# Reordering VectorE, ScalarE and GpSimd in the fourth step of a fused macaron layer

## What was changed

Nothing is computed differently. VectorE, ahead of the loop: V of chunk 3 is evicted and ev2(0) runs in front of the second statistics of chunk 4, st1(8) in front of all three, and q1(8) moves into the first turn of the loop, behind mask(3) and ev1(7). There it takes the place of st2(5), which goes behind gn(3). ScalarE: the centering of chunk 8 (xc1) in front of tn(4). GpSimd: sm1(8) and the bias add b2(1) in front of sm2(4), and in the first turn smG(3) in front of sm2(5).

```diff
         q2(1)
+        st1(8)
+        evV(3)
+        ev2(0)
         st2(4)
-        st1(8)
-        ev2(0)
-        evV(3)
-        q1(8)
         for i in range(STEADY, NC):
             mask(i - 1)
             if i + 3 < NC:
                 ev1(i + 3)
-            if i + 1 < NC:
+            if i == STEADY:
+                q1(8)
+            elif i + 1 < NC:
                 st2(i + 1)
             if i >= LATE - 1:
                 evO(i - 2)
             if i < F2_IN + 3:
                 ev2(i - 3)
             gn(i - 1)
+            if i == STEADY:
+                st2(i + 1)
...
         evG(3)
+        xc1(8)
         tn(4)
-        xc1(8)
...
+        sm1(8)
+        b2(1)
         sm2(4)
-        sm1(8)
         b1(8)
-        b2(1)
         xd1(8)
         for i in range(STEADY, NC):
-            if i + 1 < NC:
+            if i == STEADY:
+                smG(i - 1)
                 sm2(i + 1)
-            smG(i - 1)
+            else:
+                if i + 1 < NC:
+                    sm2(i + 1)
+                smG(i - 1)
```

## What the kernel has to compute

```python
x = x + 0.5 * ffn(layernorm(x), weight, bias)
x = x + attn(layernorm(x), Wq, Wk, Wv, W_G, W_O)
x = x + 0.5 * ffn(layernorm(x), weight, bias)

def ffn(x, w, bias):     # blocks of 32, FP6 grid, scale = max|block| / 7.5
    return dequant(mx_quantize(x)) @ dequant(mx_quantize(w)).T + bias

def attn(X, ...):        # 8 heads of 128, retention with a decay per head
    scores = (q @ k.T) / sqrt(128)
    ret = (scores * decay) @ v
    ret = (ret - mean(ret)) * rsqrt(var(ret) + 1e-6)      # per head
    return (silu(X @ W_G) * ret) @ W_O
```

## Baseline

| | |
|---|---|
| time, median of 3 runs | 487.58 us |
| time of the profiled execution | 486.2 us, span of its slowest core 484.4 us |
| PE busy | 431.2 us (89%) |
| DVE busy | 343.6 us (71%) |
| POOL busy | 256.5 us (53%) |
| ACT busy | 190.6 us (39%) |
| one LayerNorm half (L434, BATCH_NORM_STATS2) | 692 ns, 96 times |
| block maximum (L444) | 1216 ns, 29 times |
| scaling to the grid (L449) | 1337 ns, 29 times |
| mask (L503), V (L513), 128x1024 | 1219 ns, 1222 ns |
| one matmul 128x512 (L815) | 379 ns, 1715 times |

### One profiled run, no edit

The page is one execution under the profiler, slowest core; times in us unless marked ns, Lnnn a source line. Parts: engine busy times, 40 slices in busy tenths (PEclk is TensorE's granted clock), DMA queues, the critical chain, the costliest instruction groups (busy, mean ns, idle before and its releaser), DMA issues.

```text
span 484.4 us, 8182 instructions; the slowest of 8 cores (481.7 to 484.4 us)
## 1 busy us (share of the span) xinstructions
PE 431.2 (89%) x2410; PEld 215.6 (45%) x2456; DVE 343.6 (71%) x656; ACT 190.6 (39%) x270; POOL 256.5 (53%) x328
## 2 busy tenths in 40 slices
PE   0225799999998799999999999999999999999894
PEld 0113354545543445454544545454545454555442
DVE  3887867477788859688686868586947566756782
ACT  1547365244441161607062433416151534614400
POOL 0888776135486464654647455647451624436243
PEclk9999999999999899999999999999999999999998
DMA  7999999975354383644453533635340524233143
GB/s 197 316 178 188 186 159 186 155 102 113 74 105 83 91 183 96 99 77 132 78 140 65 153 67 87 89 87 88 85 79 13 109 45 85 47 66 65 44 153 131
DMA packets 99451, 54.47 MB, mean 112 GB/s; under 512 B 88784, under 2 KB 89040, under 8 KB 99408
## 3 DMA queue, kind: packets, MB, share of 16 engines
q1 hardware_dynamic: 93984, 43.43, 39.5%
q0 software_dynamic: 5280, 10.49, 14.4%
q10 hardware_dynamic: 144, 0.03, 0.0%
HBM read 34.28 MB, written 8.39 MB: 88 GB/s over the span
## 4 chain that ended last, share of the span: by engine, by line
PE 76%; DVE 12%; issue 7%; ACT 2%; DMA 1%; POOL 1%; DVEq 1%; ACTq 0%; POOLq 0%
PE p L815 68%; DVE p L419 2%; DVE arena L444 2%; DVE arena L434 1%; PE p L925 1%; PE p L856 1%; PE pstate L905 1%; PE p L844 1%; PE pstate L869 1%; DMA arena<-wf 1%; PE p L860 1%; ACT arena L706 1%; DVE arena L449 1%; DVE arena L522 1%; DVE arena L447 1%
## 5 line engine op out<-in xcount | busy, mean ns | idle before, releaser
L815 PE MATMUL p<-arena 128*128 128x512 bf16 x1715 | 383.2, 379 | 5.3 <-ACT arena L706 2.7
L815 PEld LDWEIGHTS p<-arena 128*128 128x128 bf16 x1760 | 170.2, 98 | 203.2 <-issue 6.6
L434 DVE BATCH_NORM_STATS2 arena<-arena 128x6 f32<-128x512 f32 x96 | 66.4, 692 | 10.1 <-DVE arena L436 2.4
L666 ACT ACTIVATE arena<-arena 128x1024 bf16<-128x1024 f32 x16 | 19.9, 1243 | 132.9 <-POOL arena L1069 132.9
L1109 POOL TENSOR_TENSOR arena<-arena 128x1024 bf16<-128x1024 fp8e4 x16 | 34.3, 2143 | 46.0 <-DVE arena L449 46.0
L678 ACT ACTIVATE arena<-p,arena 128x128 bf16<-128x128 f32 x128 | 46.4, 472 | 19.2 <-POOL arena L1082 19.2
L513 DVE TENSOR_TENSOR arena<-p,arena 128x1024 bf16<-128x1024 f32 x16 | 19.6, 1222 | 43.2 <-PE p L815 42.9
L444 DVE TENSOR_REDUCE arena<-arena 128x32 f32<-128x1024 f32 x29 | 35.3, 1216 | 16.5 <-ACT arena L657 10.5
L905 PE MATMUL pstate<-arena 128*128 128x128 bf16 x168 | 15.4, 251 | 35.2 <-POOL arena L1045 27.7
L1102 POOL TENSOR_TENSOR arena<-arena 128x1024 bf16<-128x1024 fp8e4 x16 | 30.6, 1910 | 27.8 <-DVE arena L449 27.8
L449 DVE SCALAR_TENSOR_TENSOR arena<-arena 128x1024 fp8e4<-128x1024 f32 x29 | 38.8, 1337 | 3.4 <-DVE arena L448 0.5
(11 more groups left out here) (52 smaller groups left out, 397.7 us busy)
## 6 DMA issues: line engine op xcount, KB each, us to landing
arena<-x SPq DMA_DIRECT2D x16, 512.0 KB, 6.0
out<-arena SPq DMA_DIRECT2D x16, 512.0 KB, 2.8
arena<-wf SPq DMA_DIRECT2D x8, 512.0 KB, 11.3
arena<-wk POOLq DMA_DIRECT2D x2, 1024.0 KB, 20.2
arena<-wq POOLq DMA_DIRECT2D x2, 1024.0 KB, 30.7
arena<-wg POOLq DMA_DIRECT2D x2, 1024.0 KB, 39.1
arena<-wv POOLq DMA_DIRECT2D x2, 1024.0 KB, 40.2
arena<-wo POOLq DMA_DIRECT2D x2, 1024.0 KB, 33.4
```

The lines of the kernel that those rows point to most:

```text
L434: step(e.bn_stats(bn_ln[:, n, 6 * half:6 * half + 6], x[:, 512 * half:512 * half + 512]))
L815: last = e.matmul(pair[:, half * 512:half * 512 + 512], lhs[:, kc, :], w[:, kc, half * 512:half * 512 + 512], start=(kc == 0), stop=(kc == ...
```

## Measured

The kernel now needs 0.61% less time.

The changed kernel took 484.79 us (median of 5 runs, 484.32 to 485.51) against 487.58 us before. The ratio is 0.9939, with a 95% interval from 0.9919 to 0.996, so about 3 us or 0.6% came off. The profiled execution took 484.67 us. Its slowest core has a span of 482.8 us, where it was 484.4.

What follows compares the result with a forecast made beforehand. TensorE was taken to set the end, held up twice by VectorE's order. The sum 4.2 + 1.0 - 1.5 = 3.7 us off 487.6 gave 483.9 us, range 482.4 to 486.6.

Steps and rivals of the forecast that it cites:

- the earlier start: Retention product of chunk 3 on TensorE: starts at about 156.7, where f2(1) ends, instead of 160.82, worth 4.2 us.
- the clock: Around that retention product: it runs without the fall of the granted clock to 0.78, worth about another 1 us.
- a new wait: TensorE before q(4): could reach it at 165.2, but evO(2) must empty its PSUM pair first, costing about 1.5 us.
- The two waits of 1.32 and 2.84 us: TensorE idle before the scores of chunk 3, for V's eviction, and before the retention product, for the mask; both go.
- The transposed chunk 4 lands in time for K: Normalized chunk 4 comes about 4 us later; its transpose should land near 160, before K of chunk 4 at 161.6.
- the end of this row: VectorE in the fourth step: evO(2), with the same work left before it, ends near 166.7 instead of 168.8.

## Review

### Why the prediction was right, and where its terms were off

The forecast was 483.9 us, a gain of 3.7 us; the kernel came to 484.79, a gain of 2.8 us. The forecast added 4.2 us for the earlier start, 1.0 for the clock and -1.5 for a new wait. Measured, these are 4.45, 1.64 and -3.55, together 2.5. The main steps had the right mechanism, but two terms were too small, and that they partly cancel is luck. The main cause of the gain is this: VectorE now masks the scores of chunk 3 ahead of quantizing chunk 8, so TensorE no longer idles 2.8 us before the retention product. Of the 2.6 us that the step got shorter on core 2, 0.95 us are an earlier finish of the work. The other 1.64 us are the clock, which no longer falls from 2.4 to 1.2 GHz behind the wait.

1. *The two waits of 1.32 and 2.84 us go, and the retention product starts 4.2 us earlier.* Right. Between the retention products of chunks 2 and 3 it took 30.8 us before and 26.4 us after (22.45 + 3.94, core 3), a gain of 4.45 us where the transpose for f2(1) was in time.

2. *The clock's fall is worth about 1 us.* Too small. Behind the wait the granted clock was 0.59 on core 2 of the kernel before and 1.00 on core 1, which had waited as long (2.81 us), and the stretch up to the next scores took 23.70 us and 22.06 us: 1.64 us. Six of eight cores paid 1.3 to 1.65 us, and the time is that of the slowest core. It is shown by a run and not only by the two cores: with twelve useless matmuls in the idle time of the kernel before, and the order of VectorE as it was, the clock stayed up on all cores and the kernel took 485.62 us, 0.3% less (ratio 0.9969, 0.9957 to 0.9981). The Trainium skill, page "TensorE: Matmul & The Clock Gate", section "What's actually happening", says that the gate knows two settings, half rate and full rate, and sets them by how busy the engine has been. The traces agree: in the kernel with V evicted early and chunk 8 quantized ahead of the mask, a stretch behind the wait had a granted clock of 0.50 on core 4 and 1.00 on core 6, and the 0.59 is the mean over a stretch with both levels. Which cores fall behind one and the same wait is not to be told from the wait.

3. *A new wait of 1.5 us before q(4), for evO(2).* Right in place and size (1.55 us on core 1, 1.56 on core 3), but it was taken for the only one. In the forecast ScalarE's evictions were no term of the sum. With the step about 3 us earlier, on core 3 G waited 0.62 us for K's eviction, V 0.22 us for the normalization of the heads, and the second ffn of chunk 2 0.50 us for its transpose. With the 1.56 us these are 2.90 us of idle time. Each of the four stops costs about another 0.16 us, since one matmul lasts 0.38 us and in a row a new one starts every 0.22 us (an estimate from sixteen in 3.61 us). Together that is the 3.55 us by which the stretches from the retention product of chunk 3 to that of chunk 4 grew (24.95 + 4.56 against 22.06 + 3.90). So the order of work alone brought 4.45 - 3.55 = 0.9 us, where 2.7 (4.2 - 1.5) was forecast. This is the term that was mis-sized most, and the larger clock term hid a part of it.

4. *The transposed chunk 4 lands in time for K.* Right, K waited on no core. What was not foreseen is a transpose that landed late: that for f2(1) took 4.6 to 5.2 us from issue to landing on six cores, and 3.0 us on the other two and on all cores before. TensorE waited 1.5 to 2.1 us for it. What the six have in common is a transfer of the program's own instructions (0.02 MB, queue q8) that began 2.6 to 2.7 us behind the issue, in the end of the transpose; 1054 of its 1056 packets were then done, and the last two ran 0.9 to 1.5 us later. Yet those cores took as long as the two others (from the retention product of chunk 2 it was 51.3 us to the scores of chunk 4 on all eight cores, and 81.5 to 81.9 us to the retention product of chunk 5), since they would have waited for evO(2) otherwise. With evO(2) and ScalarE's evictions put earlier still, the three waits behind vanished and the late transpose counted (50.7 us to the next scores with it, 48.9 without). But then the second ffn of chunk 2 waited 1.93 us for its transpose, which had become only 1.0 us earlier where TensorE came 2.4 us earlier, and the kernel took 487.28 us (ratio 1.0006 to before). That wait is a part of the loss; the rest is open.

5. *The two halves of the change.* The forecast summed them. They aren't independent. With V evicted early and chunk 8 quantized ahead of the mask the kernel took 487.12 us, no gain (ratio 1.0005, 0.9991 to 1.002): the scores were ready earlier, but the mask was not, and TensorE idled for about 4.1 us in all before the retention product (4.2 us in one piece, or 1.4 for the transpose and 2.7 for the mask), and the clock fell on all cores. With the mask early and V evicted late it took 486.02 us (ratio 0.9971, 0.9952 to 0.999). Both together gave 0.9939. The mask's half, without the clock, is even a small loss: from the retention product of chunk 2 to that of chunk 5 it took 83.0 to 83.4 us, with the clock up, against 82.74 on the cores of the kernel before that kept their clock.

What binds the changed step is VectorE's row of work from the first statistics behind q2(1) to the addition of wo(2) into x (evO(2)): that row took 17.64 us (166.23 - 148.59). TensorE waits for its end on two cores, and would on the six others without the late transpose. Before, it took 20.26 us (167.60 - 147.34) and did not bind at its end, where VectorE itself idled 0.50 us for TensorE's wo(2); it bound in its middle, at the mask. Its work is the same. The biggest piece of the 2.6 us is one scaling, L449, that took 2.79 us before, with a bias add of GpSimd running from 155.89 to 158.25, and 1.29 us after, with GpSimd idle. Another 0.65 us are the small L447 (0.89 and 0.24 us), also beside GpSimd before. The forecast had the end of this row nearly right, since it took the undisturbed duration.

### What to carry to other kernels

When a wait on the matrix engine is removed, follow the engine that caused it to its next delivery: here the gain in start was 4.45 us, and 3.55 us of it came back at four stops, three for evictions and one for a transpose, that had all been in time before. A wait can cost more than its length by the clock behind it, and that part can be measured by itself, by filling the wait with useless matmuls. In a kernel timed by its slowest core, a loss that hits only some cores can count in full, so compare the cores of one run before summing.

### What the runs showed of the hardware that was not expected

- The same idle time doesn't always bring the clock down. Before, gaps of 1.3 and 2.8 us with a product between them lowered it on six of eight cores. With gaps of about 1.4 and 2.7 us it fell on all that had them. After, gaps of up to 2.10, 0.63 and 0.23 us never did it in this step. With evO(2) put earlier still, a gap of 1.9 us did it on one core of eight.
- Small instructions of VectorE can stretch to the end of a large one of GpSimd. L447 on 128x32 took 0.24 us alone, and 2.33 us when it began at 156.96 beside a bias add of GpSimd that ran from 156.91 to 159.26.
- The transpose for f2(1), the same instruction, landed after 3.0 or 3.1 us on all cores of the kernel before, of that with the filler and of that with V evicted late. In the three kernels with V evicted early it took 4.5 to 5.2 us on five or six cores of eight. These are the DMA packets of the 3.3 us behind its issue, on core 2 of the changed kernel (issued 150.91, landed after 4.7 us) and then on core 1 (issued 147.55, 3.0 us):

```profile
q1 hardware_dynamic: 1054, 0.26, 41.7%
q8 instruction: 1, 0.02, 1.8%
...
q1 hardware_dynamic: 1056, 0.26, 40.4%
```

  On core 2 the last two of 1056 packets are still out, and one packet of 0.02 MB on q8, a queue that carries instructions of the program, is there. It is so in all six kernels: in all 16 late cases a q8 packet ran in these 3.3 us and 1054 packets were done, and in the 32 cases in time no q8 packet had come and 1056 were done. On the late cores of the changed kernel it came with the start of the scores (on core 0 at 151.04, the scores at 151.12). If it loads TensorE's own code, an earlier start of the scores moves it into the transpose; which engine's code it is, the profile doesn't say, and no run moved it alone.
